# Attention and mixture-of-experts layer: the last sums move to TensorE, the score products to stacked fp16 parts, the weight ring to five slots

### What does this kernel compute?

```python
# attention block
h = layernorm(x) * ln_gamma + ln_beta
fused = h @ expand.T                      # query 32, key 32, linear 512, pre_gelu 512
geglu = linear * gelu(pre_gelu)           # 256 local, 256 value
scores = query @ key.T / sqrt(32) + attn_mask        # causal, relative position
attn = softmax(scores) @ value
x = layernorm(x + (x + concat(local, attn) @ project.T))
# 32 experts, the 4 best per token, and one shared expert
scores = sqrt(softplus(x @ router_w.T))
idx = top_k(scores + expert_bias, 4); share = scores[idx] / sum(scores[idx])
out = sum_e share_e * (silu(clip(x @ wg_e.T)) * clip(x @ wu_e.T)) @ wd_e.T + shared(x)
x = layernorm(x + out)
```

### What was edited?

It has five parts.

1. **Scores.** Query and key are kept as fp16 parts stacked over partitions: `q3` is high, low, high and `k3` low, high, high, 32 partitions each. One fp16 product over 96 rows gives the three products' sum. ACT writes four copies in place of two, DVE makes the two low parts, and `qk_ready` now comes from DVE. `qk_high` and `last_ready` are new semaphores, and `ld_w` has `DEEP` of them.
2. **Ring.** Experts 0 to 19 are loaded to five slots (two of them in `logit_work`), those from 20 on to three; the loop on SP is unrolled. `split_hi` and `split_lo` read `w_slot(e)`.
3. **Splits.** 9 in sequence 0 and 6 in sequence 1 before attention, so 17 in the attention steps.
4. **Tables.** POOL's copy of `ohr` waits for the third tile's probabilities; the copy of `idt` goes to ACT, after the root of the second half.
5. **Tail.** PE sums `x1` and ACT's two scaled terms in a bank of its own for each tile, by fp32 products with the identity. DVE adds the other two. POOL does nothing. The Newton step of a pair comes a tile later, and the last tile is scaled by DVE.

```diff
@@ -38,6 +38,7 @@
 RING = 3
+DEEP, UNTIL = 5, 20
 SQ_UP = 50
@@ -47,6 +48,7 @@
 UP = 64.0
+Q_SCALE = -float(D // 8) ** -0.5 / UP
 WE = 2 * 2 * I + D
@@ -102,6 +104,18 @@
+        def ring_slot(e):
+            return e % DEEP if e < UNTIL else (e - UNTIL) % RING
+        def loads_before(e):
+            return [n for n in range(e) if ring_slot(n) == ring_slot(e)]
+        def w_slot(e):
+            s = ring_slot(e)
+            return w_in[:, s, :] if s < RING else logit_work[:, (s - RING) * WE:(s - RING + 1) * WE]
         hT = part_of(middle, 0, [DC, B * S])
@@ -110,8 +124,9 @@
         at += 2 * DC * D
-        qT = middle[0:QK, at:at + B * S]
-        kT = middle[0:QK, at + B * S:at + 2 * B * S]
+        q3 = middle[0:3 * QK, at:at + B * S // 2].bitcast(F16)
+        k3 = middle[0:3 * QK, at + B * S // 2:at + B * S].bitcast(F16)
@@ -195,9 +210,8 @@
         yg = w_hi[:, 0:2 * T * K * D].bitcast(F32).rearrange("p (j d) -> p j d", d=D)
-        weighted = part_of(front, 0, [4, 3, D])
-        two_sum = part_of(front, 12 * D, [T, D])
-        acc = part_of(front, 20 * D, [T, D])
+        weighted = part_of(front, 0, [4, 2, D])
+        acc = part_of(front, 8 * D, [T, D])
@@ -394,14 +409,7 @@
-        def on_act(t):
-            return 3 - t % 2
-        def weighted_by(t):
-            return sum(on_act(n) for n in range(t + 1))
-        SPLITS_AT_QK, SPLITS_AT_VALUES = (2, 1), 3
+        SPLITS_AT_QK, SPLITS_AT_VALUES = (3, 3), (4, 1)
@@ -418,16 +426,10 @@
             sp.dma_start(x1_dram.ap()[0:1, :], consts[0:1, 0:D]).then_inc(x1_stored, 16)
-            for e in range(RING):
-                sp.dma_start(w_in[:, e, :], experts[:, e, :]).then_inc(ld_w[e], 16)
-            with sp.Fori(1, E // RING) as n:
-                for j in range(RING):
-                    sp.wait_ge(wlo_ready, RING * n + (j - RING + 1))
-                    sp.dma_start(w_in[:, j, :], experts[:, bass.ds(RING * n + j, 1), :].rearrange("p o w -> p (o w)")).then_inc(ld_w[j], 16)
-            for e in range(E // RING * RING, E):
-                sp.wait_ge(wlo_ready, e - RING + 1)
-                sp.dma_start(w_in[:, e % RING, :], experts[:, e, :]).then_inc(ld_w[e % RING], 16)
+            for e in range(E):
+                if loads_before(e):
+                    sp.wait_ge(wlo_ready, loads_before(e)[-1] + 1)
+                sp.dma_start(w_slot(e), experts[:, e, :]).then_inc(ld_w[ring_slot(e)], 16)
             sp.wait_ge(ex_done, 2 * JOBS)
@@ -442,7 +444,10 @@
             for t in range(T):
-                sp.wait_ge(fin_ready, t + 1)
+                if t < T - 1:
+                    sp.wait_ge(fin_ready, t + 1)
+                else:
+                    sp.wait_ge(last_ready, 1)
                 sp.dma_start(out_rows[:, t, :], acc[:, t, :]).then_inc(out_stored[t % 2], 16)
@@ -451,10 +456,10 @@
             pool.wait_ge(consts_ready, 1)
             pool.wait_ge(ex_done, 2 * JOBS)
+            pool.wait_ge(p_ready, 3)
             pool.tensor_copy(ohr[:, :, :], iota16.unsqueeze(2).to_broadcast([P, P, T * K])).then_inc(counted, 1)
-            pool.wait_ge(exp_ready, T)
-            pool.tensor_copy(idt[:, :, :], iota16[:, 0:TILES].unsqueeze(2).to_broadcast([P, TILES, T * K])).then_inc(counted, 1)
@@ -495,17 +500,6 @@
                     ring_twos[j // 2 % 4][:, j % 2, :], None).then_inc(homed[j % AHEAD], 16)
-            for t in range(T):
-                s = two_sum[:, t, :]
-                pool.wait_ge(weighted_ready, weighted_by(t) - on_act(t) + 2)
-                ins = pool.tensor_tensor(s, weighted[:, t % 4, 0, :], weighted[:, t % 4, 1, :], ALU.add)
-                if on_act(t) == 3:
-                    ins.then_inc(first_sum, 1)
-                    pool.wait_ge(first_sum, t // 2 + 1)
-                    pool.wait_ge(weighted_ready, weighted_by(t))
-                    ins = pool.tensor_tensor(s, s, weighted[:, t % 4, 2, :], ALU.add)
-                ins.then_inc(two_ready, 1)
@@ -561,8 +555,8 @@
                     pe.wait_ge(smax_ready, t - 1)
-                pe.matmul(bank[t % 2][:, 0:(i + 1) * P], qT[:, tile * P:(tile + 1) * P],
-                          kT[:, b * S:b * S + (i + 1) * P], start=True, stop=True).then_inc(sc_done, 1)
+                pe.matmul(bank[t % 2][:, 0:(i + 1) * P], q3[:, tile * P:(tile + 1) * P],
+                          k3[:, b * S:b * S + (i + 1) * P], start=True, stop=True).then_inc(sc_done, 1)
@@ -810,6 +804,22 @@
+            pe.wait_ge(clipped, UNITS)
+            pe.wait_ge(ht_ready, PAIRS)
+            pe.wait_ge(y_put, 2 * PAIRS)
+            pe.wait_ge(y_even, TWOS // 2)
+            pe.wait_ge(y_odd, TWOS // 2)
+            pe.wait_ge(shared_ready, SHARED)
+            for t in range(T):
+                pe.matmul(bank[t][:, 0:D], ident, x1[:, t, :], start=True, stop=False)
+            for t in range(T):
+                pe.wait_ge(weighted_ready, 2 * t + 2)
+                for k in range(2):
+                    mm = pe.matmul(bank[t][:, 0:D], ident, weighted[:, t % 4, k, :], start=False, stop=(k == 1))
+                mm.then_inc(two_ready, 1)
         @block.vector
@@ -885,6 +895,12 @@
             for b in range(B):
+                cols, qk = slice(b * S, (b + 1) * S), bank[4 + b * JOBS % 4]
+                dve.wait_ge(qk_high, 4 * (b + 1))
+                dve.scalar_tensor_tensor(out=q3[QK:2 * QK, cols], in0=qk[0:QK, :], scalar=Q_SCALE, in1=q3[0:QK, cols],
+                                         op0=ALU.mult, op1=ALU.subtract).then_inc(qk_ready, 1)
+                dve.scalar_tensor_tensor(out=k3[0:QK, cols], in0=qk[QK:2 * QK, :], scalar=1.0 / UP, in1=k3[QK:2 * QK, cols],
+                                         op0=ALU.mult, op1=ALU.subtract).then_inc(qk_ready, 1)
                 for e in islice(experts_left, SPLITS_AT_QK[b]):
@@ -1239,22 +1255,17 @@
-            def others(t):
+            def add_part(t, k, before):
                 a = acc[:, t, :]
-                dve.wait_ge(yg_in[t], 16)
-                for k in range(on_act(t), K):
-                    added = mark(dve.scalar_tensor_tensor(
-                        out=a, in0=yg[:, t * K + k, :], scalar=pk[:, t, k:k + 1],
-                        in1=x1[:, t, :] if k == on_act(t) else a, op0=ALU.mult, op1=ALU.add))
-                    if k < K - 1:
-                        dve.wait_ge(tail, added)
-                return added
-            def all_four(t, before):
-                dve.wait_ge(tail, before)
-                dve.wait_ge(two_ready, t + 1)
-                return mark(dve.tensor_tensor(acc[:, t, :], acc[:, t, :], two_sum[:, t, :], ALU.add))
+                if before is None:
+                    dve.wait_ge(yg_in[t], 16)
+                    dve.wait_ge(two_ready, t + 1)
+                else:
+                    dve.wait_ge(tail, before)
+                return mark(dve.scalar_tensor_tensor(
+                    out=a, in0=yg[:, t * K + k, :], scalar=pk[:, t, k:k + 1],
+                    in1=bank[t][:, 0:D] if before is None else a, op0=ALU.mult, op1=ALU.add))
@@ -1273,21 +1284,24 @@
             polished = None
-            added = others(0)
             for t in range(T):
-                summed = all_four(t, added)
-                if t + 1 < T:
-                    added = others(t + 1)
-                dve.wait_ge(tail, summed)
-                measured = mark(dve.bn_stats(bst[:, t, :], acc[:, t, :]))
-                if t >= 2:
-                    polished = polish_part(t // 2 - 1, t % 2 * 2, polished)
-                dve.wait_ge(tail, measured)
+                g, part = (t - 3) // 2, (t - 3) % 2 * 2
+                added = add_part(t, 2, None)
+                if t >= 3:
+                    polished = polish_part(g, part, polished)
+                added = add_part(t, 3, added)
+                if t >= 3:
+                    polished = polish_part(g, part + 1, polished)
+                dve.wait_ge(tail, added)
+                dve.wait_ge(tail, mark(dve.bn_stats(bst[:, t, :], acc[:, t, :])))
                 dve.bn_aggr(mv[:, t, :], bst[:, t, :]).then_inc(var3_ready, 1)
-                if t >= 2:
-                    polished = polish_part(t // 2 - 1, t % 2 * 2 + 1, polished)
+            for i in range(2, 4):
+                polished = polish_part(T // 2 - 2, i, polished)
             for i in range(4):
                 polished = polish_part(T // 2 - 1, i, polished)
+            dve.wait_ge(norm_ready, T // 2)
+            dve.tensor_scalar(acc[:, T - 1, :], acc[:, T - 1, :], rs[:, T - 1:T], nt[:, T - 1, 0:1],
+                              ALU.mult, ALU.add).then_inc(last_ready, 1)
@@ -1313,8 +1327,8 @@
-                act.wait_ge(ld_w[e % RING], 16 * (e // RING + 1))
-                act.activation(w_hi[:, e * WE:(e + 1) * WE], w_in[:, e % RING, :], ACT.Copy, scale=UP).then_inc(whi_ready, 1)
+                act.wait_ge(ld_w[ring_slot(e)], 16 * (len(loads_before(e)) + 1))
```

(33 more changed lines are left out.)

11 lines of the change are left out of this document (6 added, 5 removed).

### Where does the old version spend its time?

The page is one execution under the profiler, slowest core; times in us unless marked ns, Lnnn a source line. Parts: engine busy times, 40 slices in busy tenths (PEclk is TensorE's granted clock), DMA queues, the critical chain, the costliest instruction groups (busy, mean ns, idle before and its releaser), DMA issues.

```text
span 259.7 us, 5119 instructions
## 1 busy us (share of the span) xinstructions
PE 186.1 (72%) x1464; PEld 146.0 (56%) x1464; DVE 191.1 (74%) x505; ACT 138.7 (53%) x337; POOL 80.0 (31%) x90
## 2 busy tenths in 40 slices
PE   0399992899998649858779999999899996100000
PEld 0235440387897437745658999988789985000000
DVE  2887787748889888998778989876878773206972
ACT  2778865727758634041335767654564656305563
POOL 0000006000001000007777776000656775715331
PEclk9999999559999956995999999999999999855555
DMA  6956565534564840002333332000122232249512
GB/s 191 323 217 192 169 201 168 139 104 125 179 177 127 257 151 0 0 3 68 114 102 105 104 103 61 4 4 3 67 98 74 90 106 83 101 151 352 183 63 98
DMA packets 17016, 31.54 MB, mean 121 GB/s; under 512 B 2528, under 2 KB 10080, under 8 KB 16992
## 3 DMA queue, kind: packets, MB, share of 16 engines
q1 hardware_dynamic: 13920, 22.84, 28.2%
q0 software_dynamic: 3072, 8.39, 10.1%
HBM read 24.93 MB, written 6.29 MB: 120 GB/s over the span
## 4 chain that ended last, share of the span: by engine, by line
PE 46%; DVE 23%; DMA 10%; ACT 8%; issue 7%; POOL 3%; SPq 1%; DVEq 0%; ACTq 0%; POOLq 0%
PE bank L529 23%; DMA front<-in_experts 6%; DVE w_lo L838 5%; PE bank L599 4%; PE bank L585 4%; PE bank L650 3%; PE bank L564 3%; PE bank L699 2%; PE bank L640 2%; DMA middle<-in_expand 2%; PE bank L677 2%; ACT w_hi L1317 2%; POOL choice_rows L495 1%; DMA w_hi<-choice_rows 1%; DVE front L1247 1%
## 5 line engine op out<-in xcount | busy, mean ns | idle before, releaser
L838 DVE SCALAR_TENSOR_TENSOR w_lo<-front,w_hi 128x768 f16<-128x768 f32 x32 | 32.3, 1018 | 7.6 <-ACT w_hi L1317 7.4
L1317 ACT ACTIVATE w_hi<-front 128x768 f16<-128x768 f32 x32 | 26.8, 837 | 8.0 <-DMA front<-in_experts 7.9
L1132 DVE TENSOR_SCALAR rings<-bank 128x512 f32<-128x512 f32 x36 | 24.7, 689 | 7.5 <-PE bank L529 6.9
L1474 ACT ACTIVATE rings<-bank 128x256 f16<-128x256 f32 x32 | 12.3, 383 | 30.8 <-PE bank L699 30.8
L1479 ACT ACTIVATE middle<-bank 128x256 f32 x64 | 24.4, 381 | 4.5 <-ACT middle L1479 4.4
L529 PE MATMUL bank<-rings,w_hi 128*128 128x128 f16 x256 | 26.0, 220 | 0.2 <-DVE z_sb L1152 0.2
L529 PE MATMUL bank<-w_hi,oh 128*128 x128 | 23.8, 273 | 3.2 <-issue 1.8
L495 POOL DMA_INDIRECT choice_rows<-logit_work,home x16 | 15.9, 991 | 30.9 <-DVE logit_work L1160 27.3
L529 PE MATMUL bank<-rings,w_lo 128*128 128x128 f16 x128 | 23.9, 219 | 0.0
L529 PE MATMUL bank<-w_hi,logit_work 128*128 x128 | 23.6, 273 | 0.0
L470 POOL DMA_INDIRECT logit_work<-x_rows,token x16 | 15.6, 973 | 24.7 <-DVE token L1088 20.1
(11 more groups left out here) (188 smaller groups left out, 488.2 us busy)
## 6 DMA issues: line engine op xcount, KB each, us to landing
front<-in_experts SPq DMA_DIRECT2D x32, 384.0 KB, 3.4
w_hi<-choice_rows SPq DMA_DIRECT2D x8, 512.0 KB, 7.1
front<-in_x SPq DMA_DIRECT2D x2, 512.0 KB, 5.1
x_rows<-z_sb SPq DMA_DIRECT2D x8, 128.0 KB, 2.9
out<-front SPq DMA_DIRECT2D x8, 128.0 KB, 1.7
cst<-in_consts SPq DMA_DIRECT2D x1, 740.5 KB, 8.7
middle<-in_expand SPq DMA_DIRECT2D x1, 576.0 KB, 5.8
middle<-in_expand SPq DMA_DIRECT2D x1, 512.0 KB, 7.3
```

The costliest lines, as they stand in the source:

```text
L838: dve.scalar_tensor_tensor(out=w_lo[:, cols], in0=w_in[:, e % RING, :], scalar=UP, in1=w_hi[:, cols], op0=ALU.mult, op1=ALU.subtract).then ...
L1132: dve.tensor_scalar(gu[:, u % 2, :], source[:, :], most, -most, ALU.min, ALU.max).then_inc(clipped, 1)
L1317: act.activation(w_hi[:, e * WE:(e + 1) * WE], w_in[:, e % RING, :], ACT.Copy, scale=UP).then_inc(whi_ready, 1)
L1474: act.activation(hTs[:, u % 3, 0, :], bank[HT[u % 2]][:, 0:2 * P], ACT.Copy).then_inc(hth_ready, 1)
```

### How long did it take before?

| | us |
|---|---|
| median of 3 runs (260.5 to 262.11) | 261.84 |
| the profiled execution's own time | 261.48 |
| its span, first to last instruction | 259.7 |

### What happened to the run time?

New time over old: 0.9446, so faster.

The changed kernel takes 246.11 us in the median of 4 runs (245.99 to 248.41), the kernel before beside it 261.56 in 4. The ratio is 0.9446, with a 95% interval of 0.9415 to 0.9477: 5.5% faster. The profiled execution took 246.04 us, its span is 244.2 against 259.7, and its mean granted clock 0.935 against 0.874. The forecast was 250.4 us with a range of 246.5 to 254.8. The sign is right and the size too small: 15.4 us of gain where 11.1 were summed, and the median lies 0.4 us under the range.

A forecast was written before the change was run, and what follows sets the result against it. It took ACT to pace the expansion, PE and nearly DVE to fill attention, a half clock to slow its start, and DVE to set the tail. Gains 1.4 + 1.3 + 1.3 + 2.6 + 4.5 = 11.1 from 261.48 gave 250.4 us, range 246.5 to 254.8.

The forecast's parts named there:

- A, first exponential: Expansion up to the first exponential: weight waits go, POOL's copy no longer holds DVE; exponential at 44.0, gain 1.4 us.
- no waits removed: Expansion: bound if no wait for weights is removed, first exponential at 48.1, a loss of 2.7 us.
- B, to step 4: First exponential to step 4's score reading: reading at 59.3, clock at half from about 47 to 58; 1.3 us new gain.
- Rival 1: Attention step 3: the clock does not fall, since PE's gap shrinks to some 2.6 us; 248.1 us, chance 0.18.
- a bound for a kept clock: Step 4's score reading: with full clock kept, DVE's chain sets 58.2, another 1.1 us; splits held 2.7 us.
- C, steps 5 to 7: Attention steps 5 to 7: cheaper score products on PE bring 5.03 us a step to 4.6; gain 1.3 us.
- Rival 5: Score products: fp16 over 96 rows costs as much as four passes, 2.6 us gain lost; 253.0 us, chance 0.05.
- D, to the last `x1`: End of attention: Newton step freed from POOL's copy 0.8 us, two splits done earlier 1.83 us; gain 2.6 us.
- rival 2: Expansion and attention: DVE, ACT and the ring of three take the freed time; 254.6 us, chance 0.18.
- Middle: Route, experts and write-back between last `x1` and the tail's first arrival: keep their lengths, gain 0.
- E, the tail: Tail: PE's sums replace POOL's additions; PE sets three tiles at half clock, DVE five; gain 4.5 us.
- Rival 3: Tail: PE's sums at half clock set the whole tail, 1.1 us worse; 251.5 us, chance 0.12.

The follow-up runs named there:

- the run with four passes: Changed kernel with each stacked fp16 score product issued four times over into the same bank: 246.85 us, ratio 0.9484.

### Why was the prediction right in sign and short in size?

**A, first exponential.** Forecast 1.4, measured 2.25. The waits for weights went (0.4 left), the three stages read by hand were there: PE stood at the bank from 33.1 (forecast near 34) for 0.71 us (forecast 1.7), and ACT's last GELU ended at 41.85 instead of 42.7. The stall was sized 1 us too long, and PE's last product of the expansion ended at 41.3 instead of 42; that is the difference. The ring was worth 5.7 us of first exponential, 0.7 beyond the bound that the text gave for no waits removed (48.1; measured 48.84).

**B, to step 4: the step that failed.** "I take it as fallen again at about 47 and as back at 58, as before." It fell at 45.3 and was back at 48.7. The projection started at 47.12 (forecast 48.3) and took 2.60 instead of 3.71 us, and what follows it ran at full clock. (The 4.3 us that the text calls a gain there are the time from the exponential to the projection, 44.0 to 48.3; it was 6.7 before.) 2.4 us of the 4.3 missing in the whole sum are here. The length was carried over from the kernel before, though the change replaces the score products that PE ran in that time. By the profiled executions, one of each kernel, that length goes with the kind of product: 13.6 or 13.7 us in the three kernels built on the one before with 32 rows of fp32, 10.2 in the changed kernel with them, 3.4 or 6.8 in the seven with fp16 over 96 rows and no added products. The time that PE spends in that product did not change it (four times the passes: 3.4). Rival 1, no fall at all with 248.1 us, was nearer in time than the forecast, but its condition was not met in the profiled execution of the changed kernel.

The text also gave a bound for a kept clock, 58.2, because the copy would then hold the splits by 2.7 us. They were held, at 51.23, but by 1.1 us, and the reading came at 56.04: the copy started at 48.88 and not at 50.3, and took 3.59 us and not 4.35. So the bound was 1.3 us too dear even after A's 0.85 us is taken off. Its mechanism was right: by the table under the copy's place it is the copy, and no longer the clock, that sets the reading at 56.04. The Trainium skill (SBUF — State Buffer, Who interferes with whom) says that a DVE instruction with two SBUF inputs contends with a GpSimd instruction that reads SBUF, and that the loser stands for the whole instruction. This trace agrees: beside the copy the pair took 2.92 us instead of 1.8, while the residual at 49.74, with one input from a bank, kept 0.42. It works in the other direction as well: POOL's copy takes 3.59 or 3.60 us in all the kernels here but the one before, where it starts at 39.62 and takes 4.35, and a split had been running since 39.56:

```profile
39.56 0.96 DVE L838 SCALAR_TENSOR_TENSOR w_lo<-front,w_hi 128x768 f16<-128x768 f32 x1 [0.83 <-ACT w_hi L1317]
```

It is the one start of the copy in these traces that falls into a split.

**C, steps 5 to 7.** Forecast 4.6 us a step, measured 4.50. The number is near, the reason was wrong in part: the text counted three of four passes as the saving, and passes are worth 0.10 of the 0.53 us. The rest is the 32 rows, for which the text had no term. Rival 5, a stacked product as dear as four passes, was priced at 2.6 us; the run with four passes shows 1.0 by the ratios, within their intervals.

**D, to the last `x1`.** Forecast 2.6, measured 2.99. No Newton step is near 1 us, the copy on ACT takes 1.04 (1.1 forecast). The two splits moved forward were put at 1.83 of it. With the old split counts this stretch, from the reading of step 7 to the last `x1`, takes 15.72 us against 14.49, so they are worth 1.23, and the rest of the gain is 1.76 where 0.8 was forecast for the Newton step alone. The scores have a share in that: put alone into the kernel before, they bring the stretch from 17.48 to 16.36. The copy of `idt` on ACT was not undone by itself. Part of rival 2 is there: ACT waits 1.9 us for weights from 42 to 84.

**Middle.** From the last `x1` to the first arrival 139.59 us against 139.26: 0.33 us are lost where 0 was forecast.

**E, the tail.** Forecast 4.5, measured 5.16. PE's first pair ran at half clock, as said, and DVE read 3.2 us after the arrival (2.8 forecast): 2.2 us from PE's start at 224.59, and not 1.85. But then DVE went at a pitch of 1.67 us once and 1.58 after that: PE's pair, 1.7 us at half clock and not 1.85, set two tiles and not three, and the clock was back at 229.6. Rival 3 did not come about.

**Sum.** 2.25 + 3.74 + 1.59 + 2.99 - 0.33 + 5.16 = 15.4 us. All the terms but the middle lay above the forecast's. A, C and E stayed within their bounds; B did not. The range's low end was built from one rival's gain and A's better half, and had no case in which all terms were better at once.

Undone one at a time from the changed kernel, by the ratios: the ring costs 5.9, the scores 3, the copy's place nothing that can be told, the splits -1.1; the tail, done alone, 5.4. They sum to 13.3 of 14.5 us (1 - 0.9446 of 261.5); some of it only comes with two parts together.

### What carries over to other kernels?

A low granted clock is a cost with a length of its own, and here the length went with the work that PE did in it: when a change replaces that work, the length must not be carried over from the profile before. A product over few rows can cost more than its passes; here the weight loads around it no longer overlapped, and filling the rows took 0.43 us off a step even where no pass was saved. Where two limits cover the same stretch, here the clock and the held splits, taking one away can show nothing, and both must be tried together. And one profile shows one execution: compare its mean clock with those of the other runs before a reading of the clock is made general.
